# Logits and counts of the attention's steps in the bank of the attention's output

## The diff under test

For steps before 30 (`BESIDE_O`) the logits (16 columns) and the counts (40 columns) go behind the output's 256 columns in `o_ps`. TensorE makes them ahead of that step's output instead of behind it, and waits ahead of each output for the reading of the earlier ones; q waits for neither any more. VectorE reads the logits in the same step's `norms`, and the counts (`rows_of`, cut out of `place`) right behind them, both after it has taken the output and ahead of the operations that make `VE`; so the logits of pairs 0 to 11 are read in step 2p+7, not 2p+8. From step 30 on the places and the order stay, with waits rewritten.

```diff
         tr_ps = ps("tr_ps", [128, 512])
         q_ps = ps("q_ps", [128, 512])
         LOGITS = 2 * 2 * T
-        COUNTS = q_ps[0:T, 0:(GROUP + 1) * E]
...
-        BIASED_AT = {2 * p + 8: p for p in range(13)} | {33: 13, 35: 14, 36: 15}
+        BIASED_AT = {2 * p + 7: p for p in range(12)} | {32: 12, 33: 13, 35: 14, 36: 15}
...
+
+        BESIDE_O = 30
+
         def logits_ps(p):
+            if 2 * p + 7 < BESIDE_O:
+                return o_ps[0:T, D:D + 2 * E]
             return (tr_ps[0:T, 0:2 * E] if p == B // 2 - 1 else q_ps[0:T, LOGITS:LOGITS + 2 * E])
+
+        def counts_ps(s):
+            counts = (GROUP + 1) * E
+            return o_ps[0:T, D + 2 * E:D + 2 * E + counts] if ROUTED[s][4] < BESIDE_O else q_ps[0:T, 0:counts]
...
                 if valid(i - 2):
                     dve.wait_ge(x2_stats, i - 1)
                     nc.vector.bn_aggr(MV[0:T, m, 3, :], ST[0:T, 3, :]).then_inc(x2_mv, 1)
+                if i < BESIDE_O:
+                    biased_logits(i)
+                    for s in routed(3, i):
+                        rows_of(s)
                 if -4 <= i + 1 <= B + 2:
                     need(dve, ctx_mv, KT * min(i + 5, B))
                     need(dve, x_mv, min(i + 6, B))
...
-            def place(s):
+            def biased_logits(i):
+                if i in BIASED_AT:
+                    p = BIASED_AT[i]
+                    dve.wait_ge(lg_done, p + 1)
+                    need(dve, negexp_ready, p // 2)
+                    nc.vector.tensor_tensor(LG[:, 2 * (p % 2):2 * (p % 2) + 2, :],
+                                            logits_ps(p).rearrange("p (a e) -> p a e", e=E),
+                                            LBR[:, :].unsqueeze(1).broadcast_to([T, 2, E]), ALU.add)\
+                        .then_inc(lg_ready, 1)
+
+            def rows_of(s):
                 dve.wait_ge(off_done, s + 1)
                 need(dve, off_ready, s)
-                blk = slice(s * GROUP, (s + 1) * GROUP)
-                ring = slice(GROUP * s % RING, GROUP * s % RING + GROUP)
-                nc.vector.tensor_tensor(ROWS[:, :, :], COUNTS[:, 0:GROUP * E].rearrange("p (a e) -> p a e", e=E),
+                need(dve, choosing, 3 * s)
+                nc.vector.tensor_tensor(ROWS[:, :, :], counts_ps(s)[:, 0:GROUP * E].rearrange("p (a e) -> p a e", e=E),
                                         BASE[:, :].unsqueeze(1).broadcast_to([T, GROUP, E]), ALU.add)\
                     .then_inc(rows_ready, 1)
                 dve.wait_ge(rows_ready, s + 1)
-                nc.vector.tensor_tensor(BASE[:, :], COUNTS[:, GROUP * E:(GROUP + 1) * E], BASE[:, :], ALU.add)\
+                nc.vector.tensor_tensor(BASE[:, :], counts_ps(s)[:, GROUP * E:(GROUP + 1) * E], BASE[:, :], ALU.add)\
                     .then_inc(off_ready, 1)
+
+            def place(s):
+                dve.wait_ge(rows_ready, s + 1)
+                blk = slice(s * GROUP, (s + 1) * GROUP)
+                ring = slice(GROUP * s % RING, GROUP * s % RING + GROUP)
                 nc.vector.tensor_tensor(CH[:, :, :], ROWS[:, :, :], ROUTE[:, 1, blk, :], ALU.mult)\
                     .then_inc(choosing, 1)
...
             def step(i):
-                if i in BIASED_AT:
-                    p = BIASED_AT[i]
-                    dve.wait_ge(lg_done, p + 1)
-                    need(dve, negexp_ready, p // 2)
-                    nc.vector.tensor_tensor(LG[:, 2 * (p % 2):2 * (p % 2) + 2, :],
-                                            logits_ps(p).rearrange("p (a e) -> p a e", e=E),
-                                            LBR[:, :].unsqueeze(1).broadcast_to([T, 2, E]), ALU.add)\
-                        .then_inc(lg_ready, 1)
+                if i >= BESIDE_O:
+                    biased_logits(i)
...
                     route(s)
                 for s in routed(3, i):
+                    if i >= BESIDE_O:
+                        rows_of(s)
                     place(s)
...
-            def count_rows():
+            def count_rows(s):
                     for k, (w, jj) in enumerate(parts):
-                        last = nc.tensor.matmul(COUNTS[:, to * E:(to + 1) * E], w[:, :], SELB[:, jj, :],
+                        last = nc.tensor.matmul(counts_ps(s)[:, to * E:(to + 1) * E], w[:, :], SELB[:, jj, :],
...
+            def logits(i):
+                if i in LOGITS_AT:
+                    p = LOGITS_AT[i]
+                    pe.wait_ge(xnt_ready, 2 * (2 * p + 2))
+                    need(pe, lg_ready, p)
+                    if BESIDE_O <= i and p < B // 2 - 1:
+                        pe.wait_ge(q_ready, B)
+                        need(pe, off_ready, counted(i))
+                    for jj in range(2):
+                        b = 2 * p + jj
+                        for kt in range(DT):
+                            last = nc.tensor.matmul(logits_ps(p)[:, jj * E:(jj + 1) * E],
+                                                    XNS[:, kt, (b % 4) * T:(b % 4 + 1) * T], GW[:, kt, :],
+                                                    start=kt == 0, stop=kt == DT - 1)
+                    last.then_inc(lg_done, 1)
+
+            def counts(i):
+                for s in routed(3, i):
+                    pe.wait_ge(route_ready, 4 * s + 1)
+                    need(pe, off_ready, s)
+                    if i >= BESIDE_O:
+                        pe.wait_ge(q_ready, B)
+                        need(pe, lg_ready, biased(i))
+                    count_rows(s).then_inc(off_done, 1)
...
                     p = (i + 2) // 2
                     pe.wait_ge(x1t_ready, p + 1)
                     need(pe, q_ready, 2 * p)
-                    need(pe, lg_ready, (i - 8) // 2 + 1)
-                    need(pe, off_ready, counted(i))
                     for h in range(2):
                         for kt in range(DT):
...
                     b = i - 2
                     pe.wait_ge(ct_ready, b + 1)
                     need(pe, xmid_ready, b)
+                    need(pe, lg_ready, sum(1 for j in LOGITS_AT if j < min(i, BESIDE_O)))
+                    need(pe, off_ready, counted(min(i, BESIDE_O)))
+                    if i < BESIDE_O:
+                        logits(i)
+                        counts(i)
                     if b == 0:
...
-                if i in LOGITS_AT:
-                    p = LOGITS_AT[i]
-                    pe.wait_ge(xnt_ready, 2 * (2 * p + 2))
-                    need(pe, lg_ready, p)
-                    if p < B // 2 - 1:
-                        need(pe, q_ready, 2 * min((i + 1) // 2 + 1, B // 2))
-                        need(pe, off_ready, counted(i))
-                    for jj in range(2):
-                        b = 2 * p + jj
-                        for kt in range(DT):
-                            last = nc.tensor.matmul(logits_ps(p)[:, jj * E:(jj + 1) * E],
-                                                    XNS[:, kt, (b % 4) * T:(b % 4 + 1) * T], GW[:, kt, :],
-                                                    start=kt == 0, stop=kt == DT - 1)
-                    last.then_inc(lg_done, 1)
-                for s in routed(3, i):
-                    pe.wait_ge(route_ready, 4 * s + 1)
-                    need(pe, q_ready, 2 * min((i + 1) // 2 + 1, B // 2))
-                    need(pe, off_ready, s)
-                    need(pe, lg_ready, biased(i))
-                    count_rows().then_inc(off_done, 1)
+                if i >= BESIDE_O:
+                    logits(i)
```

## The program it belongs to

```python
x = x + xattn(layernorm(x), ctx)          # q, k, v, softmax(q k^T) v, Wo
h = layernorm(x)
scores = sigmoid(h @ gate_w.T + lb_bias)  # logits: 8 per token
topw, topi = top_k(scores, 2); topw = topw / (topw.sum() + 1e-8)
out = 0
for e in range(E):
    m = topi == e                         # cnt = m.sum()
    wmean = (topw * m).sum() / max(cnt, 1)
    out = out + where(m.any(-1), mlp(h, e) * wmean, 0)
x = x + out + mlp(h, shared)
```

## Baseline

| | |
|---|---|
| time, median of 3 | 491.09 us (490.2 to 491.9) |
| profiled execution, its own time | 491.23 us |
| its span in the profile | 489.5 us |
| PE busy | 402.3 us, 82% |
| VectorE (DVE) busy | 276.8 us, 57% |
| GpSimd (POOL) busy | 245.9 us, 50% |
| ScalarE (ACT) busy | 223.5 us, 46% |
| mean granted TensorE clock | 0.932 of full speed |

### One profiled run, no edit

How to read it: one execution, slowest core, us unless ns; L and a number is a source line. 1 busy time by engine, 2 the same in 40 slices (tenths; PEclk the granted TensorE clock), 3 DMA queues, 4 the chain that set the end, 5 groups by cost and what they waited for, 6 DMA issues and landing times.

```text
span 489.5 us, 9866 instructions
## 1 busy us (share of the span) xinstructions
PE 402.3 (82%) x2628; PEld 346.4 (71%) x2628; DVE 276.8 (57%) x1079; ACT 223.5 (46%) x528; POOL 245.9 (50%) x288
## 2 busy tenths in 40 slices
PE   1776999998989896998899857698898988879970
PEld 1654778877777785877788736588787877759960
DVE  1434566666666669466749708454343434414896
ACT  0245577665556554455357203155363544534210
POOL 1436577444566868466774752324544546453000
PEclk9989999999999999799989867599999999988976
DMA  7974233211222222112321220344434444324995
GB/s 205 235 193 142 91 109 107 70 47 46 65 61 74 83 86 87 42 40 56 128 65 50 78 74 3 87 120 130 149 114 131 133 127 142 93 77 108 294 321 183
DMA packets 40197, 54.44 MB, mean 111 GB/s; under 512 B 5678, under 2 KB 31025, under 8 KB 40018
## 3 DMA queue, kind: packets, MB, share of 16 engines
q1 hardware_dynamic: 32514, 38.32, 28.8%
q0 software_dynamic: 6144, 14.75, 8.7%
q10 hardware_dynamic: 1488, 0.75, 0.5%
HBM read 34.34 MB, written 20.51 MB: 112 GB/s over the span
## 4 chain that ended last, share of the span: by engine, by line
PE 53%; DVE 16%; issue 12%; another core or an unknown queue 4%; DMA 4%; ACT 3%; POOL 3%; SPq 2%; ACTq 1%; DVEq 0%; POOLq 0%
PE x2t_ps L1393 6%; PE ct_ps L1300 6%; PE s_ps L1253 5%; PE q_ps L1273 5%; PE o_ps L1311 4%; PE x2t_ps L1215 4%; DVE x_sb L760 3%; PE pt_ps L1413 3%; PE x2t_ps L1262 2%; DMA tile<-token_rows 2%; PE s_ps L1413 2%; PE s_ps L1215 2%; POOL rstd L568 2%; DVE stats L624 2%
## 5 line engine op out<-in xcount | busy, mean ns | idle before, releaser
L599 POOL DMA_INDIRECT expert_rows<-tile_out,row_to x64 | 63.1, 986 | 72.3 <-ACT tile_out L1148 57.9
L551 POOL DMA_INDIRECT token_rows<-send,send_rows x64 | 63.4, 990 | 23.1 <-issue 16.2
L574 POOL TENSOR_SCALAR ctx_norm<-ctx_raw,rstd,minus_mean_rstd 125x192 f32<-125x192 f32 x96 | 47.2, 503 | 49.5 <-issue 40.0
L568 POOL TENSOR_TENSOR rstd<-var_eps,minus_half 128x5 f32<-128x5 f32 x39 | 47.1, 1209 | 36.9 <-DVE var_eps L648 36.2
L1253 PE MATMUL s_ps<-ctx_norm_t,q_t 97*112 97x375 f32 x128 | 47.9, 498 | 2.2 <-ACT probs L1067 1.2
L1045 ACT ACTIVATE ctx_norm_t<-x2t_ps 97x750 f32<-97x750 f32 x32 | 25.5, 797 | 41.5 <-PE x2t_ps L1262 37.3
L1393 PE MATMUL x2t_ps<-gate_up_hi,tile_t_hi 128*128 x128 | 41.0, 320 | 3.4 <-issue 3.0
L1300 PE MATMUL ct_ps<-probs_t,ctx_norm 125*97 125x112 f32 x384 | 42.8, 262 | 0.0
L957 DVE TENSOR_TENSOR tile_hidden<-x2t_ps,tile_silu 128x256 f32<-128x256 f32 x32 | 13.5, 421 | 47.7 <-ACT tile_silu L1140 47.5
L1300 PEld LDWEIGHTS ct_ps<-probs_t,ctx_norm 125*97 125x97 f32 x384 | 39.9, 167 | 0.0
L1273 PE MATMUL q_ps<-x_norm_t,a_sb 128*97 128x224 f32 x128 | 29.3, 375 | 11.8 <-DVE logits_sb L776 6.8
(11 more groups left out here) (242 smaller groups left out, 1119.6 us busy)
## 6 DMA issues: line engine op xcount, KB each, us to landing
ctx_raw<-in_ctx_in SPq DMA_DIRECT2D x32, 281.2 KB
tile<-token_rows SPq DMA_DIRECT2D x64, 129.0 KB
back<-expert_rows SPq DMA_DIRECT2D x16, 448.0 KB, 9.4
out<-x_sb SPq DMA_DIRECT2D x8, 448.0 KB, 4.7
x_sb<-in_x SPq DMA_DIRECT2D x1, 3136.0 KB, 27.9
stage<-in_gate_up_t SPq DMA_DIRECT2D x8, 320.0 KB, 3.3
token_rows<-send SPq DMA_DIRECT2D x8, 129.0 KB, 4.7
token_rows<-send,send_rows POOLq DMA_INDIRECT x64
```

Of the source, the lines that this page charges most:

```text
L551: nc.gpsimd.indirect_dma_start(token_rows, bass.IndirectOffsetOnAxis(ap=SLOT[:, b, k:k + 1], axis=0), SEND[0:T, b % RING, :], None, bounds ...
L568: nc.gpsimd.tensor_tensor(RS[:, j, :], VE[:, j, :], HALF[:, :], ALU.pow).then_inc(rstd_ready, 1)
L574: nc.gpsimd.tensor_scalar(X2N[:, (i + 3) % 4, t, 0:DC], RAW[:, (i + 3) % 4, t, :], RS[0:KP, j, t:t + 1], NM[0:KP, j, t:t + 1], ALU.mult, A ...
L599: nc.gpsimd.indirect_dma_start(expert_rows, bass.IndirectOffsetOnAxis(ap=DEST[:, p % 4, k:k + 1], axis=0), YO[p % OUTS][:, k, :], None, bo ...
```

## On the chip

The edit saved 3.2% of the run time.

| | before | changed |
|---|---|---|
| time, median of 10 runs each | 490.37 us (485.75 to 492.07) | 476.25 us (469.64 to 479.52) |
| ratio in the comparison | | 0.9677, 95% interval 0.9628 to 0.9726 |
| profiled execution, its own time | 491.23 us | 478.28 us |
| its span | 489.5 us | 476.5 us |
| PE busy | 402.3 us, 82% | 395.4 us, 83% |

Of the changed kernel's ten runs the comparison counts the six fastest (median 474.45 us, and 490.37 x 0.9677 is 474.5 us), and the profiled execution is one of the slower ones. The change is worth 3.2%, nearly 16 us, by the comparison, 14.1 us by the medians of all ten runs, and 13.0 us between the two spans.

What follows compares the result with a forecast made beforehand. The prediction took TensorE to set the pace in the attention's steps, its largest repeated gap in front of q. Sum: 491.1 - 11.8 (q's waits) + 3 (come back) - 1.5 (clock), about 481; predicted 481.0 us, range 476.0 to 487.5.

Steps and rivals of the forecast that it cites:

- q waits for VectorE's late reading of its own bank: Attention steps, before q: VectorE reads logits and counts there behind ranking and placing; usual wait 0.94 us, worst 3.53.
- All 11.8 us become free: In front of the q product: the whole 11.8 us wait of q's group goes away with VectorE's reader off q's bank.
- About 3 us come back: Odd steps: logits and counts (0.70, 0.72 us) delay the output for VectorE, so next scores wait at times; about 3 us.
- The clock's dip shrinks, 1.5 us: Slice with granted clock at 0.7 of full speed, an estimated 3 us lost: the dip should shrink, 1.5 us more gained.
- VectorE's early reading makes the new wait harmless: In front of the attention's output: its reader comes right behind the previous output, ahead of routing, so it should be done.
- Logits and counts ahead of the output, 12 us, if VectorE sets the pace: Odd steps: 12 logits and 5 counts all paid, 12 us, plus 2 us of clock, giving 493; chance of slower 0.05.

## Review

### Why the change won more than forecast

The main cause is that TensorE's q product no longer waits for VectorE's late reading of q's bank. In the kernel before, q of an even step could not start before VectorE had read the logits and counts out of q's bank, and VectorE came to that behind its ranking or placing. These waits came to 11.8 us. The change moves logits and counts to the bank of the attention's output, whose next use comes 3.2 us after q's start (184.70 and 187.89 us in step 24). With q's wait for VectorE put back alone, the changed kernel took 499.9 us instead of about 476; with the new bank kept but the reading as late as before, 475.7 us, where the kernel before took 488.4. The time between the same two q products (of steps 8 and 28), called the stretch below, fell from 138.81 to 124.73 us, by 14.1 us.

The prediction was 481.0 us, range 476.0 to 487.5. Measured was a ratio of 0.9677 to 490.37, which is 474.5 us (interval 472.1 to 476.9), below the range; the median of all ten runs, 476.25 us, lies just inside it. Direction and mechanism were right; what failed is the size of two terms of the sum, the 3 us expected back (measured 1.5) and the 1.5 us for the clock (measured 3.3). Point by point:

- **q waits for VectorE's late reading of its own bank.** Right. All of q's idle time (11.8 us on the page) is 0.0 in the changed kernel.
- **All 11.8 us become free.** Right: 11.3 us of them lie between the two q products, and 0.5 at the first.
- **About 3 us come back.** This is one of the two terms that were mis-sized. 1.5 us came back, as two waits of the scores for the probabilities (0.51 and 0.96 us), both in steps where a ranking operation of VectorE, beside a GpSimd operation of 2.1 us, took 2.7 and 3.0 us instead of 0.42. Elsewhere VectorE, although it gets the output 0.7 or 1.4 us later, is done before the next scores. The prediction took the 2.67 us of the one ranking operation as they were; GpSimd's operation beside it made them, it is still there in the changed kernel, and all of the new waits come from it.
- **The clock's dip shrinks, 1.5 us.** The other mis-sized term. The prediction put the loss in the dip at 3 us and then counted half of it. The gap that came ahead of the dip went away as a whole, and the dip with it: 6.8 us at a clock of 0.52 before, full speed over the whole stretch after. That is 3.3 us. That the gap makes the dip was tested: with q's wait put back in that one step, a gap of 3.88 us came back and behind it 6.8 us at 0.51, and the stretch grew by 5.84 us, more than the gap.
- **VectorE's early reading makes the new wait harmless.** The wait is harmless: the output does not wait in the changed kernel. But the early reading was not needed for it. Read late as before (logits at the start of the next step, counts in the placing), the stretch takes 125.07 us, 0.34 more. What mostly protects TensorE is the distance from q to the output in its own order. Early reading is worth much only if the bank stays q's: with logits and counts put back there and the rest as changed, the kernel took 478.6 us, the stretch is still 10.3 of the 14.1 us shorter, and q waits 0.6 us behind each placing.
- **Logits and counts ahead of the output, 12 us, if VectorE sets the pace**, the way to the other side. The mechanism is real, and its 14 us in all (12 and 2 of clock) were about right: TensorE's order alone, in the kernel before, made the waits in the stretch 9.1 us longer, cost some 6 us of clock besides, and took 506.5 us against 491.5. It didn't come about because in the changed kernel q no longer waits on the end of VectorE's step.

With the two terms at their measured size the same sum gives 491.1 - 11.8 + 1.5 - 3.3 = 477.5 us, inside the range. Of the 3.0 us from there to 474.5, 0.7 is the kernel before (490.4 against 491.1), 0.4 shorter waits for the norms, and 0.5 shorter q products. The other 1.4 us stay open; they lie within the spread of the runs (469.6 to 479.5 us for the changed kernel), whose mean clocks go from 0.930 to 0.951. The profiles differ by as much where these kernels do much the same work: behind q of step 28 they take from 260.5 to 267.5 us. Whether the new bank would win as much with TensorE's old order wasn't tried: there the logits, made behind the output, would come while VectorE still takes the output out of the same bank, and would have to wait for it.

The Trainium skill, PSUM — Partial Sum Buffer, section "PSUM bank collisions raise a hardware error", says that TensorE's write and VectorE's read in one bank and the same group of 32 partitions at the same time are an error, also at different columns; by that rule such a wait has to stay. No run here shows it, as every kernel keeps the wait.

### What to carry to other kernels

When a small result must share a bank with a large one, choose the bank by the schedule: the one whose next write comes latest behind the small result's reader. Here 3.2 us of distance took 13.7 us off the stretch with late reading, and early reading without that distance 10.3 us. Judge an order of TensorE's work only together with the waits around it: the same order lost 15 us where q waited for a late reader and was part of a gain of 16 us where it did not. And price a long gap with the clock behind it: here gaps of 3.4 to 4.1 us cost another 1.5 to 3.3 us each (6.7 or 6.8 us at a mean clock of 0.77 to 0.51).

### What the runs showed of the hardware

- A VectorE operation and a GpSimd operation kept each other waiting. A TENSOR_TENSOR of VectorE that takes 0.42 us elsewhere took 2.67 to 3.02 us when GpSimd's TENSOR_TENSOR of 2.09 us overlapped it, and VectorE's TENSOR_SCALAR of 0.17 us took 2.64 to 2.78 us. In the kernel before, VectorE's record begins at 191.88 and ends at 194.55 us, and GpSimd's goes from 192.17 to 194.26, so VectorE's ended only behind GpSimd's:

```profile
192.17 2.09 POOL L559 TENSOR_TENSOR xn_lo<-xn_t_all,xn_hi 128x896 fp32r<-128x896 f32 x1
```

  Behind the steps it once went the other way: the same operation of GpSimd, begun at 305.5 us, took 4.72 us, while VectorE's TENSOR_TENSOR of 2.28 us ran from 305.96. The Trainium skill, SBUF — State Buffer, section "SBUF: two separate sides", says that the port pair that the two engines share is an exclusive lock held for a whole instruction, and that the one that starts first gets it. The trace agrees on the lock, but not, by its records, on who gets it: it is VectorE's operation that is recorded first in the steps, by 0.29 to 0.66 us, and still waits.
- Where such a collision falls is luck of the schedule. GpSimd's first operation of this kind came at the end of VectorE's ranking in the kernel before (it began at 165.36, the ranking's last operation ended at 165.44 with its usual 0.42 us), and met it in the changed one (2.70 us at 159.47). Moving both operations by one step made two collisions out of one.
- The granted clock fell to half (1.2 of 2.4 GHz) behind each gap of 3.4 us or more in front of q: six gaps, in the kernel before, the two with q's wait put back and the one with TensorE's order alone changed. The gap's length alone does not decide it. In this last one the clock also fell behind three gaps of 2.0 us (0.66 from 157 to 162 us, 0.67 from 191 to 196, 0.66 from 226 to 231) and not behind a fourth (1.00 from 129.2 to 134). With q's wait put back in all steps it stayed at 1.00 for 5 us behind each of five gaps of 1.73 to 1.75 us. With GpSimd's operations moved it fell behind gaps of 1.78 us in front of another product (0.50 from 180 to 183.6 us, 0.66 from 211 to 213.8).
